# A new order of the attention turn, and log decay factors in 32-row tiles, in a two-layer attention and feed-forward kernel

**Profile.** One profiled execution on the slowest core, in us unless ns is written; L12 is line 12 of the kernel. 1 busy time (PEld: TensorE's weight loads), 2 busy tenths in 40 slices (PEclk: granted clock), 3 DMA queues, 4 the chain that ended last, 5 costly groups with the idle time before them and its releaser, 6 DMA issues.

```text
span 808.9 us, 16362 instructions
## 1 busy us (share of the span) xinstructions
PE 713.7 (88%) x4942; PEld 528.2 (65%) x4942; DVE 610.2 (75%) x1620; ACT 584.3 (72%) x1298; POOL 425.2 (53%) x629
## 2 busy tenths in 40 slices
PE   3877989989999899998998989984678899999996
PEld 2675776767768677676776776863435566666664
DVE  4584867877778778786787877875468799999995
ACT  2455677777877778777787787773656788888885
POOL 6653545545446364554655545544034566666665
PEclk9889999999999999999999999997799999999999
DMA  9101102121121211211202111100412233433421
GB/s 300 39 2 53 52 28 79 33 74 53 39 78 39 65 52 39 86 36 60 78 13 91 52 39 52 39 14 27 130 52 70 82 109 94 124 88 110 128 65 61
DMA packets 72622, 55.06 MB, mean 68 GB/s; under 512 B 20093, under 2 KB 72318, under 8 KB 72582
## 3 DMA queue, kind: packets, MB, share of 16 engines
q1 hardware_dynamic: 64134, 50.37, 19.7%
q10 hardware_dynamic: 8448, 4.20, 1.8%
HBM read 29.39 MB, written 20.97 MB: 62 GB/s over the span
## 4 chain that ended last, share of the span: by engine, by line
PE 43%; DVE 32%; ACT 12%; issue 7%; POOL 3%; DMA 1%; SPq 0%; DVEq 0%; ACTq 0%; POOLq 0%
PE bank L609 10%; DVE st L1018 8%; PE bank L574 8%; PE bank L559 7%; PE bank L626 5%; ACT nrm L702 4%; PE bank L582 4%; PE bank L567 4%; DVE C L1221 3%; DVE x L1163 3%; PE bank L618 3%; DVE hh L1176 2%; DVE x L1179 2%; DVE hmax L1224 2%; DVE mv L1021 2%
## 5 line engine op out<-in xcount | busy, mean ns | idle before, releaser
L609 PE MATMUL bank<-WGU,fqT 128*128 128x512 bf16 x512 | 126.1, 386 | 12.2 <-ACT D L808 5.1
L894 POOL TENSOR_TENSOR rs<-ve,minus_half 128x4 f32<-128x4 f32 x64 | 79.7, 1246 | 86.5 <-DVE ve L1024 85.1
L702 ACT ACTIVATE nrm<-x,shift,rs 128x256 f32<-128x256 f32 x128 | 66.5, 590 | 46.6 <-POOL shift L901 44.9
L567 PE MATMUL bank<-ident,nrm 128*128 128x128 f32 x256 | 55.0, 303 | 50.9 <-ACT nrm L702 44.0
L1221 DVE SCALAR_TENSOR_TENSOR C<-bank,fback,D 128x1024 f32<-128x1024 f32 x64 | 82.1, 1284 | 17.8 <-ACT D L808 12.6
L909 POOL TENSOR_SCALAR_AFFINE_SELECT D<-D 128x512 f32<-128x512 f32 x64 | 41.1, 666 | 100.1 <-ACT D L740 100.1
L609 PEld LDWEIGHTS bank<-WGU,fqT 128*128 128x128 bf16 x512 | 48.9, 99 | 65.8 <-DVE C L1221 15.8
L923 POOL TENSOR_TENSOR hh<-us,head_scale 128x256 f32<-128x256 f32 x64 | 44.0, 697 | 82.6 <-ACT usq L764 82.6
L808 ACT ACTIVATE D<-bank,fback 128x1024 f32<-128x1024 f32 x64 | 71.3, 1114 | 21.0 <-PE bank L609 20.2
L812 ACT ACTIVATE fhT<-bank 128x1024 f16<-128x1024 f16 x64 | 65.5, 1023 | 21.6 <-PE bank L618 20.8
L1224 DVE TENSOR_REDUCE hmax<-C 128x1 f32<-128x1024 f32 x64 | 78.1, 1220 | 2.2
(11 more groups left out here) (174 smaller groups left out, 1693.0 us busy)
## 6 DMA issues: line engine op xcount, KB each, us to landing
out_dram<-x SPq DMA_DIRECT2D x32, 512.0 KB, 3.0
xg<-in_x_dram SPq DMA_DIRECT2D x16, 512.0 KB, 3.3
cg<-in_ctx_dram SPq DMA_DIRECT2D x16, 512.0 KB, 3.4
rows_q<-fq ACTq DMA_DIRECT2D x16, 256.0 KB, 2.3
xg<-out_dram SPq DMA_DIRECT2D x8, 512.0 KB, 4.6
cg<-out_dram SPq DMA_DIRECT2D x8, 512.0 KB, 4.9
raw<-in_L_ffn_w_gate_dram SPq DMA_DIRECT2D x1, 1024.0 KB, 8.0
x<-in_L_ffn_w_up_dram SPq DMA_DIRECT2D x1, 1024.0 KB, 10.5
```

Source lines behind the costliest of these rows:

```text
L567: mm = pe.transpose(o[:, c * P:(c + 1) * P], nrm[:, b, c * P:(c + 1) * P], ident[:, :])
L609: mm = pe.matmul(ps[k + half], fqT[:, s, c, :], WGU[:, c, which, half * 512:(half + 1) * 512], start=(c == 0), stop=(c == EC - 1))
L702: act.activation(nrm[:, b, :], src[:, b, :], ACT.Identity, scale=rs[i][:, b:b + 1], bias=shift[i][:, b:b + 1]).then_inc(done, 1)
L894: pool.tensor_tensor(rs[i][:, :], ve[i][:, :], minus_half[:, 0:GB], ALU.pow).then_inc(rstd[i], 1)
```

**Timings so far.**

- time, median of 3 runs: 816.94 us (810.99 to 819.92)
- the profiled execution: 810.74 us, its span 808.9 us
- PE busy: 713.7 us, 88% of the span
- PE weight loads (PEld): 528.2 us, 65%
- DVE: 610.2 us, 75%
- ACT: 584.3 us, 72%
- POOL: 425.2 us, 53%
- chain that ended last: PE 43%, DVE 32%, ACT 12%, issue 7%, POOL 3%

**Task.**

```python
# x, ctx_1024: (64, 128, 256) float32: 64 batches of 128 rows
x = x + mlstm(layernorm(x), ctx, ctx, igate_w, igate_b, fgate_w, fgate_b, out_w)
x = x + layernorm(x) @ (ternary(w0) * scale).T
x = x + cross_attention(layernorm(x), ctx, Wq, Wkv)           # one head of 256, softmax
x = x + bitlinear(silu(bitlinear(h, w_gate)) * bitlinear(h, w_up), w_down)   # h = layernorm(x)

# mlstm, 4 heads of 64, per batch and head:
log_fg = log_sigmoid(fg)                       # forget gate, from q, k, v
cs = cumsum(log_fg); cs_shift = cs one row later
log_D = (cs - cs_shift.T, lower triangle) + ig.T
D = exp(log_D - max_log_D)                     # row maximum
C = (qk / 8) * D
h = C / max(|sum C|, exp(-max_log_D)) @ v      # then normalised per head, and scaled
# bitlinear quantises its rows to 8 bits by the row maximum, and its weights to -1, 0, 1
```

**Change tried.** The list of stages is put in another order, and with it the order of work on ScalarE, GpSimd and VectorE. TQ (four banks, each with the x and context transposes of one batch) becomes TC (context) and TX (x), with two banks each and two batches in a bank; the two halves of TT become TA, at the end of a turn, and TB, at the start of the next. GA and the running maximum with its split move from the turn of m to the turn of n, one turn earlier. The sums of the four batches lie on rows 0, 32, 64 and 96 on of a 128-row tile, 24 rows each: three copies of four heads' input-side terms and three of the same for the maximum. One scan serves both, since its first operand (`running`) lets a row either keep its value or take the running maximum. The split then handles 128 x 128 instead of 96 x 256 elements, and the DX matmuls of batch b read rows 32 b to 32 b + 31 alone, with the four batches issued in alternation. The 0/1 matrices `pick` and `unpick` have 128 x 4 x 128 elements in place of 96 x 16 x 128, and VectorE instead of GpSimd makes them. The values `vg` get three buffers, so the loop of the turns is written out for six turns and runs twice, where it was two turns and ran six times. The load of the next x goes ahead of the store of a finished group.

The core of the diff:

```diff
-STAGES = ("GA", "T1", "F0", "DX", "MB", "QK", "W0", "T2", "SC", "UA", "WT", "UB", "O",
-          "TQ", "WG", "VG", "WS", "WU", "TT", "WD")
-NEW, MID, OLD = {"TQ", "TT", "VG"}, {"GA", "DX", "MB", "QK", "UA", "UB"}, {"T1", "F0", "T2", "SC", "WT", "O"}
+STAGES = ("TB", "TC", "DX", "MB", "QK", "T1", "F0", "W0", "UA", "TX", "UB", "WG", "VG", "WS", "T2", "SC",
+          "GA", "WU", "TA", "WT", "O", "WD")
+NEW = {"TC", "TX", "VG", "GA", "TA"}
+MID = {"TB", "DX", "MB", "QK", "UA", "UB"}
+OLD = {"T1", "F0", "T2", "SC", "WT", "O"}
 SUMS, WEIGHTS = {"WS"}, {"W0", "WG", "WU", "WD"}
-USES = {"UA": 2, "UB": 2, "TT": 2, "GA": 1, "MB": 1, "WS": 1, "W0": 1, "WG": 2, "WU": 2, "WD": 2}
+USES = {"TB": 1, "TC": 2, "TX": 2, "UA": 2, "UB": 2, "TA": 1, "GA": 1, "MB": 1, "WS": 1, "W0": 1, "WG": 2, "WU": 2,
+        "WD": 2}
 
 
...
+                        o = [open_("DX", b) for b in range(GB)]
+                        tile = [slice(32 * b, 32 * b + 32) for b in range(GB)]
                         for b in range(GB):
-                            o = open_("DX", b)
-                            pe.matmul(o[:, :], spl[q][:, 0, :], pick[:, 4 * b:4 * b + 4, :],
+                            pe.matmul(o[b][:, :], spl[q][tile[b], :], pick[tile[b], :, :],
                                       start=True, stop=False, skip_group_check=True)
-                            for h in range(NH):
-                                mm = pe.matmul(o[:, h * P:(h + 1) * P], unpick[:, 4 * b + h, :],
-                                               spl[q][:, 1, :], start=False, stop=True,
-                                               skip_group_check=True)
-                            shut(mm, "DX", b)
-                    if stage == "TQ":
+                        for h in range(NH):
+                            mm = [pe.matmul(o[b][:, h * P:(h + 1) * P], unpick[tile[b], h, :], spl[q][tile[b], :],
+                                            start=False, stop=True, skip_group_check=True) for b in range(GB)]
                         for b in range(GB):
-                            o = open_("TQ", b)
-                            pe.wait_ge(qn_ready, GB * n + b + 1)
-                            if b == 0:
-                                pe.wait_ge(c_in[p], 8 * (n - p) + 16)
+                            shut(mm[b], "DX", b)
+                    if stage == "TC":
+                        pe.wait_ge(c_in[p], 8 * (n - p) + 16)
+                        for i in range(GB // 2):
+                            o = open_("TC", i)
...
                             for c in range(EC):
-                                mm = pe.transpose(o[:, (2 + c) * P:(3 + c) * P],
-                                                  cg[:, p, b, c * P:(c + 1) * P], ident[:, :])
-                            shut(mm, "TQ", b)
-                    if stage == "TT":
-                        for r in range(EC):
-                            o = open_("TT", r)
-                            for c in range(EC):
-                                mm = pe.matmul(o[:, :], GT[:, c, r * P:(r + 1) * P],
-                                               qcT[p][:, EC + c, :, :].rearrange("p b t -> p (b t)"),
-                                               start=(c == 0), stop=(c == EC - 1))
-                            shut(mm, "TT", r)
+                                for k in range(2):
+                                    mm = pe.transpose(o[:, (2 * c + k) * P:(2 * c + k + 1) * P],
+                                                      qn[:, 2 * i + k, c * P:(c + 1) * P], ident[:, :])
+                            shut(mm, "TX", i)
+                    if stage in ("TA", "TB"):
+                        rows_at, turned = (0, qcT[p]) if stage == "TA" else (1, qcT[q])
+                        o = open_(stage)
+                        for c in range(EC):
+                            mm = pe.matmul(o[:, :], GT[:, c, rows_at * P:(rows_at + 1) * P],
+                                           turned[:, EC + c, :, :].rearrange("p b t -> p (b t)"),
+                                           start=(c == 0), stop=(c == EC - 1))
+                        shut(mm, stage)
                     if stage == "VG":
                         for b in range(GB):
                             o = open_("VG", b)
-                            moved("TQ", b)
+                            moved("TC", b // 2)
+                            moved("TX", b // 2)
                             for c in range(EC):
                                 pe.matmul(o[:, 0:VG], qcT[p][:, EC + c, b, :], WX[:, c, :],
                                           start=(c == 0), stop=False, skip_group_check=True)
@@ -535,16 +546,17 @@
                             shut(mm, "VG", b)
                     if stage == "GA":
                         o = open_("GA")
-                        pe.wait_ge(g_ready, 2 * m + 2)
-                        lf = nlf[:, :, :].rearrange("p k r -> p (k r)")
-                        ig = igr[:, :, :].rearrange("p k r -> p (k r)")
-                        pe.matmul(o[0:96, 0:P], lf, before[:, :], start=True, stop=False)
-                        pe.matmul(o[0:96, 0:P], ig, ident[:, :], start=False, stop=True)
-                        shut(pe.matmul(o[0:96, P:2 * P], lf, upto[:, :], start=True, stop=True), "GA")
+                        pe.wait_ge(g_ready, 2 * n + 2)
+                        lf = nlf[:, :, :].rearrange("p b r -> p (b r)")
+                        ig = igr[:, :, :].rearrange("p b r -> p (b r)")
+                        pe.matmul(o[:, 0:P], lf, before[:, :], start=True, stop=False)
+                        pe.matmul(o[:, 0:P], ig, ident[:, :], start=False, stop=True)
+                        shut(pe.matmul(o[:, P:2 * P], lf, upto[:, :], start=True, stop=True), "GA")
                     if stage == "MB":
                         o = open_("MB")
                         pe.wait_ge(m_ready, m + 1)
-                        shut(pe.matmul(o[:, 0:16], mT[:, :], ident[0:16, 0:16], start=True, stop=True), "MB")
+                        picked = ident[:, :].rearrange("p (b j) -> p b j", j=32)[:, :, NH:2 * NH]
+                        shut(pe.matmul(o[:, 0:16], mT[:, :], picked, start=True, stop=True), "MB")
...
+                weights = isinstance(m, int) and m == 0
                 if m is not None:
-                    normalise(1, x1, m, nrm_ready[0])
-                if w is not None and z is None:
+                    key_copy("TB", keyT[q][:, 1, :])
+                if n is not None:
+                    half_copies("TC", EC)
+                if m is not None:
+                    for b in range(GB):
+                        o, done = filled("DX", b)
+                        act.activation(D[:, b, :, :], o[:, :].rearrange("p (h s) -> p h s", h=NH),
+                                       ACT.Exp).then_inc(done, 1)
+                    o, done = filled("MB")
+                    act.activation(thr[q][:, :], o[:, 0:16], ACT.Exp).then_inc(done, 1)
+                if z is not None:
+                    normalise(1, x1, z, nrm_ready[0])
+                    turned_copies("T1", x1T)
...
+                if n is not None:
+                    act.wait_ge(shift_ready[0], n + 1)
+                    for b in range(GB):
+                        act.activation(qn[:, b, :], xg[:, p, b, :], ACT.Identity, scale=rs[0][:, b:b + 1],
+                                       bias=shift[0][:, b:b + 1]).then_inc(qn_ready, 1)
...
+                if w is not None:
...
+                if m is not None:
+                    products_out("UA")
+                if n is not None:
+                    half_copies("TX", 0)
+                if m is not None:
+                    products_out("UB")
+                if w is not None:
                     store_rows(w)
...
+                if y is not None:
+                    normalise_rows(y)
+                if n is not None:
+                    vg_copy(0)
+                if z is not None:
+                    normalise(2, x2, z, nrm_ready[1])
+                if n is not None:
+                    for b in range(1, GB):
+                        vg_copy(b)
+                if z is not None:
+                    turned_copies("T2", x2T)
+                if n is not None:
+                    act.wait_ge(gstep, 4 * n + 3)
+                    act.activation(gexp[:, :, :], gabs[:, :, :], ACT.Exp, scale=-1.0).then_inc(g_exp, 1)
+                    act.wait_ge(g_exp, n + 1)
+                    act.activation(glog[:, :, :], gexp[:, :, :], ACT.Ln, bias=1.0).then_inc(g_log, 1)
+                if y is not None:
+                    scale_rows(y, (0, 1))
+                if n is not None:
+                    o, done = filled("GA")
+                    act.activation(ncs[:, :], o[:, P:2 * P], ACT.Copy)
+                    act.activation(am[:, :], o[:, 0:P], ACT.Copy).then_inc(done, 1)
+                if z is not None:
                     for b in range(GB):
-                        scale_row(b)
```

(189 more changed lines are left out.)

311 lines of the change are left out of this document (83 added, 228 removed).

**Effect.** Faster: a run takes 5.6% less time than it did.

| | before | after |
|---|---|---|
| time, median | 815.35 us (4 runs, 810.99 to 819.92) | 768.58 us (4 runs, 767.75 to 772.03) |
| the profiled execution | 810.74 us, span 808.9 us | 772.03 us, span 770.3 us |
| PE busy | 713.7 us, 88% | 686.9 us, 89% |
| DVE busy | 610.2 us, 75% | 622.8 us, 81% |
| ACT busy | 584.3 us, 72% | 573.9 us, 75% |

The ratio is 0.944, with a 95% interval of 0.9393 to 0.9488: faster. Medians differ by 46.8 us.

A forecast was written before the change was run, and what follows sets the result against it. TensorE, busy nine tenths of the attention phase, was taken as the bound, waiting mainly for normalised rows. 817 - 18 (DX) - 20 (order) + 5 (new waits) = 784 us, range 764 to 814 us.

The forecast's parts named there:

- the two reasons: Attention phase: DX in four overlapping row groups, 18 us; the new stage order shortening waits for normalised rows, 20 us.
- 18 us for the decay matmuls (DX): DX stage: four batches overlap in four row groups, 1.9 to 0.8 us, 1.1 us less a turn over 16 turns.
- 20 us for shorter waits before transposes of normalised rows: Before T2 and T1: more matmuls ahead in the new order, 20 us back of 27 us of recurring waits.
- 5 us lost to new waits: Before WT and SC: short new waits, since ACT has other work between transpose and copy; 5 us.
- about 11: Between F0 and T2: UA, TX, UB and VG give about 11 us of matmuls, so T2's wait should nearly go.
- 27 us of recurring waits: TensorE before transposing normalised rows (L567): 38.9 us in 31 waits, 11.6 us at a pipeline end, about 27 us recurring.
- Setup and drain "equal": Setup and drain around the turns: left equal; no gain or loss counted.
- The way to a slower result: ACT's order becomes the chain; VG, T2, SC, WT wait: 3 us a turn, 827 us; slower by over 1%: 0.10.

**Why the direction and the range held, and one of the two reasons did not.**

The kernel went from 815.35 to 768.58 us (ratio 0.944, 0.9393 to 0.9488). The forecast was 784 us, from 764 to 814 us, as a sum of 18 us for the decay matmuls (DX), 20 us for shorter waits before transposes of normalised rows, and 5 us lost to new waits.

**The main cause is the new order, and in it the room between F0 and T2.** With the new order alone, and the old decay sums on the full array, the kernel took 766.9 us, ratio 0.9422 (0.9388 to 0.9457): the whole gain. T2 transposes rows that VectorE, GpSimd and ScalarE must make from F0's result. Before, 4.2 us of matmuls lay between F0's end and T2; TensorE waited 1.07 us and then transposed at ScalarE's pace, 1.75 us. After, 9.7 us lie between (the forecast said about 11); there is no wait, and T2 takes 0.91 us. That is 1.91 us of the 2.71 us by which the turn of 33.01 us became 30.30 us. The second part is T1, the transposes ahead of F0, which now have the stages DX, MB and QK ahead of them: with the order alone their wait and they together fell from 2.61 to 1.13 us. The short DX uncovers part of that wait again, 2.25 us. Moving T2 ahead of VG in the new kernel, with ScalarE serving it at once, brought back a wait of 1.34 us and made it 831.3 us, 63 us more, of which part is a lower clock behind the wait.

**Right in the main: what bounds the kernel.** The forecast held that TensorE is the engine whose waits count, and that those before the transposes of normalised rows are the ones to remove. In 50 to 540 us they fell from 26.2 to 12.7 us, 13.5 us where the forecast had 20, and TensorE stayed busy nine tenths of the time in turns that are 2.5 us shorter on average. But its idle time in sum did not fall, it went from 36.9 to 45.4 us (2.5 to 2.9 us a turn). What fell is the time that a turn's matmuls count as busy, from 30.8 to 27.9 us, and part of that had been ScalarE's pace.

**Wrong: "1.1 us less a turn, 18 us over 16 turns" from DX in four row groups.** The duration was nearly right: forecast as 0.8 us, it went from 1.85 to 0.55 us, 1.30 us less. Its worth was nothing. In the old order, T2 starts when its rows are normalised, 5.14 us after the end of F0 (5.18 us with the short DX), and DX lies in the shadow of that wait: with the 32-row tiles alone the wait grew from 1.07 to 2.32 us and the kernel took 826.7 us, ratio 1.0151 (1.0119 to 1.0183). In the new order ScalarE sets the stretch from DX to F0 with its exponentials, normalising and copies: 5.19 us with the short DX, 5.29 us with the old one of 1.85 us, 5.18 us with one of 1.24 us. The step that failed is that a shorter matmul stage was subtracted in full although the next stage on TensorE waits for another engine; the forecast named that wait in its next paragraph and did not join the two. The Trainium skill, TensorEngine Tiling (Array Packing), section Performance Considerations, says that after a fourfold gain on TensorE the copying out of PSUM may become the bottleneck and that both ScalarE and VectorE should do it. The trace agrees with the first: ScalarE, which empties DX's banks with the four exponentials, took 2.09 us for them where DX took 0.55 us. It took 2.08 us where DX took 1.85 us, so it was the slower one already. No run here shares this work between the two engines.

**Too small: the order's gain, 20 us less 5.** It was read from idle time alone, 27 us of recurring waits. Transposes paced by ScalarE count as busy, so the 0.84 us a turn that T2 won by finding its rows ready, 13 us over 16 turns, was not in the sum. Nor was the same in T1, which with the order alone fell from 2.06 to 1.13 us, 15 us over 16 turns. The transposes of x and context, now two batches to a bank, took 0.24 us a turn less; no run isolates that.

**The new waits were put in the wrong place.** The forecast had 5 us of them, before SC and WT, and VectorE off the path. Before SC and WT nearly none appeared. Before the decay sums (GA) there was one in every turn, 1.26 us in most and 20.8 us from 50 to 540 us, for the gates on VectorE, which did a product of 1.21 us ahead of the last of them. About 0.3 us of such a wait a turn was there before the change too. The loop written out for six turns brought another that nobody forecast, 3.2 us idle and a turn 5 us longer where its second round starts; the trace does not name its cause.

**So two errors stood against each other.** DX brought nothing instead of 18 us, the order about 47 us instead of 15 (20 less 5). Together that is some 15 us below the forecast, and inside its range by luck: the first error made up for more than half of the second, 18 of 32 us.

**Setup and drain "equal": nearly.** The first GA starts 2.5 us later, because VectorE now makes the 0/1 matrices (with GpSimd making them, in the new order alone, it started at 30.8 us in place of 33.6), the drain is 1.0 us shorter and the feed-forward phase 2.0 us. That phase starts at 589.2 us in the kernel before, by its first matmul, and not at about 605 us.

**The way to a slower result** (ScalarE's order becomes the chain and VG, T2, SC and WT each wait for it, 827 us) did not happen in the new kernel, but it is close by: with T2 moved ahead of the value products and ScalarE doing the rows of the second phase first, T2 waited 3.36 us and the kernel took 847.9 us.

Left open: how much of the order's 47 us each smaller move brought on its own (the place of T1, the split keys, the merged transposes, GA one turn earlier). Only T2's place was moved by itself.

**What to carry to other kernels.**

When an engine waits for another at stage S, time saved on any stage that lies between S's source and S is worth nothing; first put other work in between, and count what it hides, and only then shorten. Read the pace of a stage too: a group of matmuls that takes twice as long as its twin while it counts as busy is waiting in small steps. A shorter matmul stage can make a kernel slower, by a longer gap and the lower clock behind it; test a saving by itself in the old order before it is credited.

**What the runs showed of the hardware.**

- The granted clock of TensorE after a gap. Waits of 1.07 us (before) and 1.26 us (after the change) left it at 1.00 over the next 1.75 and 3.13 us, the level of 2.4 GHz. After a gap of 2.32 us it fell towards the level of 1.2 GHz: 0.63 and 0.64 over the next 4.7 us, with the SC stage in 2.74 us in place of 1.86, and 1.00 again over the 7.8 us behind them. After 3.36 us it was 0.50 and 0.59 over the next 6.3 us. With a wait of 1.34 us behind which the transposes themselves came in steps, it was 0.74 and then 0.51. The Trainium skill, TensorE: Matmul & The Clock Gate, section Part 1: The HAM clock gate, puts it that "the default state is throttled, and activity releases the throttle". The trace agrees: the granted clock fell with the gaps of 2.32 and 3.36 us and was 1.00 again behind a run of matmuls.
- Added work made a kernel faster: 1.4 us a turn of matmuls that nobody reads took the kernel with the old order and the 32-row tiles from 826.7 to 811.8 us, with the wait back from 2.32 to 0.97 us and the granted clock at 1.00 behind it.
- Row groups. Twenty DX matmuls took 1.85 us over the full array, 0.55 us in four row groups in alternation, 1.24 us in the same row groups batch after batch. Of the 1.30 us, 0.69 need the alternation in the order of issue.
